# Six tiles of the adjacency matrix a round in place of seven, and the rest ahead of the product

**Profile.** One profiled execution on the slowest core, in us unless ns is written; L12 is line 12 of the kernel. 1 busy time (PEld: TensorE's weight loads), 2 busy tenths in 40 slices (PEclk: granted clock), 3 DMA queues, 4 the chain that ended last, 5 costly groups with the idle time before them and its releaser, 6 DMA issues.

```text
span 5690.3 us, 125144 instructions
## 1 busy us (share of the span) xinstructions
PE 3619.5 (64%) x25880; PEld 2385.7 (42%) x25881; DVE 3726.6 (65%) x15359; ACT 965.5 (17%) x2597; POOL 2816.0 (49%) x3351
## 2 busy tenths in 40 slices
PE   3655555564555555557717777768587787868877
PEld 1443344333444444443215555542355554423322
DVE  8866666669999999985625555542677775452233
ACT  2000000011111111110002222220355551000000
POOL 0677777756666666663777777740233330000000
PEclk9999999999999999998856777768899995579998
DMA  1111111144444444465628888887377775549776
GB/s 42 31 33 30 30 34 30 30 118 108 117 118 117 118 117 118 117 106 162 198 78 257 260 259 263 260 187 306 114 218 221 221 221 128 122 180 394 318 316 265
DMA packets 903703, 904.80 MB, mean 159 GB/s; under 512 B 336882, under 2 KB 805874, under 8 KB 903089
## 3 DMA queue, kind: packets, MB, share of 16 engines
q1 hardware_dynamic: 589452, 684.90, 38.2%
q0 software_dynamic: 92464, 100.07, 8.4%
q10 hardware_dynamic: 221664, 118.33, 7.1%
HBM read 644.83 MB, written 257.98 MB: 159 GB/s over the span
## 4 chain that ended last, share of the span: by engine, by line
PE 23%; DVE 20%; DMA 19%; POOL 17%; issue 16%; ACTq 2%; ACT 2%; DVEq 2%; SPq 0%; POOLq 0%
POOL slots L556 13%; DMA h_d<-WK 10%; DVE WK L1093 6%; PE ps L1859 5%; PE ps L2014 5%; DMA WK<-A_sd 5%; DVE WK L1088 3%; POOL F L602 3%; PE ps L1772 3%; DMA WK<-A_ds 2%; PE ps L1808 2%; PE ps L2028 1%; PE ps L2026 1%; DVE WK L1070 1%; PE ps L1739 1%
## 5 line engine op out<-in xcount | busy, mean ns | idle before, releaser
L602 POOL DMA_INDIRECT F<-p_d,srci x832 | 826.0, 993 | 221.9 <-issue 190.8
L556 POOL DMA_INDIRECT slots<-small x782 | 809.9, 1036 | 231.6 <-issue 231.6
L593 POOL DMA_INDIRECT F<-y_d,NR x832 | 805.4, 968 | 222.4 <-issue 191.5
L1859 PE MATMUL ps<-WK,xb 128*128 128x512 bf16 (+3 forms) x2100 | 515.1, 373 | 86.3 <-DMA WK<-A_sd 38.8
L1088 DVE SCALAR_TENSOR_TENSOR WK<-WK,ps 128x128 f32<-128x128 f32 x1407 | 481.8, 342 | 65.8 <-PE ps L1772 59.9
L1791 PE MATMUL ps<-WK 128*128 128x64 f32 x1664 | 408.6, 428 | 141.7 <-issue 99.9
L1715 PE MATMUL ps<-WK 25*128 25x25 f32 x1564 | 342.4, 384 | 236.6 <-DVE WK L906 236.6
L1772 PE MATMUL ps<-WK 128*128 128x128 bf16 x1407 | 185.8, 310 | 445.2 <-DVE WK L1093 445.2
L2014 PE MATMUL ps<-F,WK 128*128 128x64 bf16 x4224 | 401.0, 216 | 100.8 <-DVE WK L1070 38.3
L1715 PEld LDWEIGHTS ps<-WK 25*128 25x128 f32 x1564 | 336.9, 327 | 261.7 <-DVE WK L906 134.7
L1791 PEld LDWEIGHTS ps<-WK 128*128 128x128 f32 x1664 | 370.5, 328 | 164.1 <-issue 163.9
(11 more groups left out here) (388 smaller groups left out, 7515.8 us busy)
## 6 DMA issues: line engine op xcount, KB each, us to landing
WK<-A_sd SPq DMA_DIRECT2D x125, 832.0 KB, 7.8
WK<-A_sd SPq DMA_DIRECT2D x125, 768.0 KB, 7.7
WK<-dlrow_d SPq DMA_DIRECT2D x624, 128.0 KB, 3.2
A_sd<-WK SPq DMA_DIRECT2D x804, 64.0 KB
WK<-A_ds SPq DMA_DIRECT2D x50, 832.0 KB, 7.8
h_d<-WK ACTq DMA_DIRECT2D x208, 192.0 KB
WK<-h_d SPq DMA_DIRECT2D x208, 192.0 KB, 3.8
g_d<-WK POOLq DMA_DIRECT2D x208, 192.0 KB
```

Source lines behind the costliest of these rows:

```text
L556: nc.gpsimd.indirect_dma_start(out=slots, out_offset=bass.IndirectOffsetOnAxis(ap=idx[0:lanes, b, k:k + 1], axis=0), in_=rec[0:lanes, b, k ...
L593: nc.gpsimd.indirect_dma_start(out=l_y[:, n % 4, k, :], out_offset=None, in_=table, in_offset=bass.IndirectOffsetOnAxis(ap=yidx[:, n * H + ...
L602: nc.gpsimd.indirect_dma_start(out=pgr[:, n % 3, k, :], out_offset=None, in_=p_d, in_offset=bass.IndirectOffsetOnAxis(ap=srci[:, n * H + k ...
L1859: last = nc.tensor.matmul(ps[0:rows, c, 0:c_w], lhs, rows_in[:, j % 5, c_at - at:c_at - at + c_w], start=begin, stop=end)
```

**Old kernel.**

| what | us |
|---|---|
| median of 3 runs (5691.5 to 5698.89) | 5693.53 |
| the profiled execution, and its span | 5691.79, 5690.3 |
| gathers of Y in the build, first and last start | 1269.8, 2563.4 |
| gathers of P, first and last start | 2651.9, 3810.9 |
| product 0 on TensorE, start and length | 2645.71, 122.75 |
| busy: PE, DVE, ACT, POOL | 3619.5, 3726.6, 965.5, 2816.0 |

**Task.**

```python
edge_index = jnp.stack([src, dst])
x = _layernorm(x + _L0_gnn_ref(edge_type_12, edge_index, x, ...))   # mean of x[src] @ W[type] by dst and type
x = _layernorm(x + _L1_gnn_ref(x, edge_index, ...))
x = _layernorm(x + _L2_gnn_ref(x, src, dst, ...))                   # segment sums of x[src] by dst, x[dst] by src
x = _layernorm(x + _L3_gnn_ref(edge_index, x, ...))                 # sum of x[src] by dst
# in _L1: every edge has a row of its own
f = x[concat(self, src)]
dsum = segment_sum(f, concat(self, dst))
h = relu(bn(concat([f, dsum[concat(self, dst)]]) @ W_unite + b_unite))
```

**Modification.** A round of the build holds six tiles of A, in 208 rounds (1,248 tiles). The other 159 are made in 27 rounds by a new function on VectorE and TensorE, after P and before product 0, with their stores on SyncE and ScalarE. P is now stored to memory ahead of them, so the gathers of P start then; SyncE stores 18 of the gathered steps between the rounds. In a round, two one-hots now come before the first running sum.

```diff
-MA = 201
-AT = 7
+MA = MR
+AT = 6
+TILES = 1407
+REST_A = list(range(MA, (TILES + AT - 1) // AT))
+PG_REST = 2 * len(REST_A) // 3
...
@@ SyncE
-                        if q == 0 and n == 4:
-                            after(sp, "PrN")
-                            sp.dma_start(p_d..., NT_[1]...).then_inc(S("p_out"), 16)
...
-                            ahead = (n - 7) // 2
+                            ahead = PG_REST + (n - 7) // 2
...
+            after(sp, "PrN")
+            sp.dma_start(p_d..., NT_[1]...).then_inc(S("p_out"), 16)
+            for u in REST_A:
+                count = min(4, in_group(u))
+                at = load(sp, tab, u * AT, count, A_ROWS * NB - NP + NB - 1)
+                for k in range(count):
+                    sp.wait_ge(S("bl_acc"), u * AT + k + 1)
+                    sp.dma_start(block_at(A_sd_d, at[k]), b_acc[:, k, :]).then_inc(S(f"bl_out{k}"), 16)
+                past = u - REST_A[0] + 1
+                if past % 3 != 1:
+                    s = past // 3 * 2 - (past % 3 == 0)
+                    pg_store(s, s % 3, s // 3 + 1)
             for k in range(AT):
-                sp.wait_ge(S(f"bl_out{k}"), OUT_A)
+                sp.wait_ge(S(f"bl_out{k}"), OUT_A[k])
             product_rows(0, A_sd)
-            for s in range(PH // 2 - 3, LEAD):
+            for s in range(PG_REST + PH // 2 - 3, LEAD):
                 pg_store(s, s % 3, s // 3 + 1)
@@ VectorE, a round of the build
-                running(0)
                 if n is not None:
                     wait_count(dve, S("bl_mm"), ...)
-                for k in range(1, 4):
-                    hot(b_oS, slm, 2 * k - 2)
-                    hot(b_oS, slm, 2 * k - 1)
+                for k in range(3):
+                    hot(b_oS, slm, 2 * k)
+                    hot(b_oS, slm, 2 * k + 1)
                     running(k)
...
@@ VectorE, after P
+            def rest_of_A():
+                for n in REST_A + [REST_A[-1] + 1]:
+                    first = (n - MA) * AT
+                    if n <= REST_A[-1]:
+                        dve.wait_ge(S("bl_mm"), (n - 1) * 2)
+                    size = in_group(n) if n <= REST_A[-1] else 0
+                    for k in range(AT):
+                        for j in range(2 * k, min(2 * k + 2, 2 * size)):
+                            o, column = (b_oS, slm[:, MA * AT:]) if j < size else (b_oD, dlm2)
+                            last = V.tensor_scalar(o[...], iotab[:], column[...], None, ALU.is_equal)
+                            if j == 2 * size - 1:
+                                last.then_inc(S("bl_oh"), 1)
+                        if n > MA and k < in_group(n - 1):
+                            u = n - 1
+                            if k % 4 == 0:
+                                dve.wait_ge(S("bl_mm"), u * 2 + k // 4 + 1)
+                            dve.wait_ge(S(f"bl_out{k}"), u * 16)
+                            dve.wait_ge(S("bl_acc"), u * AT + k)
+                            V.scalar_tensor_tensor(out=b_acc[:, k, :], in0=b_acc[:, (k - 1) % AT, :], scalar=same2[...],
+                                                   in1=ps[...], op0=ALU.mult, op1=ALU.add).then_inc(S("bl_acc"), 1)
@@ ScalarE, after PrN
+            for u in REST_A:
+                if in_group(u) > 4:
+                    at = load(act, tab, u * AT + 4, AT - 4, A_ROWS * NB - NP + NB - 1)
+                    for k in range(4, AT):
+                        act.wait_ge(S("bl_acc"), u * AT + k + 1)
+                        act.dma_start(block_at(A_sd_d, at[k - 4]), b_acc[:, k, :]).then_inc(S(f"bl_out{k}"), 16)
@@ TensorE, between to_N("PrN") and product(0)
+            def rest_of_A():
+                for n in REST_A:
+                    pe.wait_ge(S("bl_oh"), n + 1)
+                    size = in_group(n)
+                    for k in range(size):
+                        if k % 4 == 0:
+                            pe.wait_ge(S("bl_acc"), n * AT - AT + min(k + 4, AT))
+                        last = nc.tensor.matmul(ps[...], b_oS[...], b_oD[...], start=True, stop=True)
+                        if k in (3, size - 1):
+                            last.then_inc(S("bl_mm"), 1)
+                pe.wait_ge(S("bl_acc"), TILES)
```

More of the change, by code:

```diff
@@ L61 @@
 H = 4
-LAST = MA * AT - 1
+LAST = TILES - 1
 ASIZE = P * NP
@@ L69 @@
 OUT_Y = MR // 4 * 64
-OUT_A = MA * 16
+OUT_A = [(TILES - k + AT - 1) // AT * 16 for k in range(AT)]
+PG_REST = 2 * len(REST_A) // 3
 PARAMS = ["L0_gnn_bias", "L1_gnn_b_unite", "L1_gnn_g1", "L1_gnn_be1", "L1_gnn_b_gconv", "L1_gnn_g2",
@@ L348, in build @@
         tab = RW[D:D + 1, 0:3 * NT].bitcast(i32)
+        dlm2, same2 = (small[:, k * 160:k * 160 + TILES - MA * AT] for k in range(2))
         pairs, dwords = words[:, 0:4 * P], words[:, 4 * P:4 * P + STEPS_D]
@@ L486, in tile_rows, with in_group @@
                 held[0] = [None] * (2 * (at - first) if isinstance(first, int) else 0) + list(rows)
+        def in_group(n):
+            return min(AT, TILES - n * AT)
         def tile_row(n):
@@ L707, in rounds @@
                             wait_count(sp, S("odeg"), n - 4)
-                        if q == 0 and n == 4:
-                            after(sp, "PrN")
-                            sp.dma_start(p_d.rearrange("(b p) d -> p b d", p=P), NT_[1].rearrange("p (b d) -> p b d", d=D)).then_inc(S("p_out"), 16)
                         sp.dma_start(arow[:, j % 5, 0:w], adj[bass.ds((i * PB + j // 2) * P, P), at:at + w]).then_inc(S(f"arow{j % 5}"), 16)
                         if q == 0 and j % 2 and n >= 7:
-                            ahead = (n - 7) // 2
+                            ahead = PG_REST + (n - 7) // 2
                             pg_store(ahead, ahead % 3, ahead // 3 + 1)
@@ L764, in _ @@
             held = [None]
+            after(sp, "PrN")
+            sp.dma_start(p_d.rearrange("(b p) d -> p b d", p=P), NT_[1].rearrange("p (b d) -> p b d", d=D)).then_inc(S("p_out"), 16)
+            for u in REST_A:
[8 more added lines that the diff above has]
+                    pg_store(s, s % 3, s // 3 + 1)
             for k in range(AT):
-                sp.wait_ge(S(f"bl_out{k}"), OUT_A)
+                sp.wait_ge(S(f"bl_out{k}"), OUT_A[k])
             product_rows(0, A_sd)
-            for s in range(PH // 2 - 3, LEAD):
+            for s in range(PG_REST + PH // 2 - 3, LEAD):
                 pg_store(s, s % 3, s // 3 + 1)
@@ L1064, in _ @@
             link(V.memset(epsc[:], EPS))
+            V.tensor_copy(dlm2, dlm[:, MA * AT:TILES])
+            V.tensor_copy(same2, same[:, MA * AT:TILES])
             mark(V.memset(b_acc[:, AT - 1, :], 0.0), "consts2")
@@ L1095, in hot @@
                             last.then_inc(S("bl_oh"), 1)
-                running(0)
                 if n is not None:
                     wait_count(dve, S("bl_mm"), (n - 1) * 2 if not isinstance(n, int) or n > 1 else 0)
-                for k in range(1, 4):
-                    hot(b_oS, slm, 2 * k - 2)
-                    hot(b_oS, slm, 2 * k - 1)
+                for k in range(3):
+                    hot(b_oS, slm, 2 * k)
+                    hot(b_oS, slm, 2 * k + 1)
                     running(k)
-                hot(b_oS, slm, 6)
                 hot(b_oD, dlm, 0)
-                running(4)
                 hot(b_oD, dlm, 1)
-                hot(b_oD, dlm, 2)
                 if x is not None:
@@ L1111, in build @@
                     V.tensor_scalar(l_oDT[:, b % 2, :], l_row[:, b % 2, :], pcol[:], None, ALU.is_equal).then_inc(S("l0_tr"), 1)
-                running(5)
+                running(3)
                 if y is not None:
@@ L1118, in build @@
                                     l_oT[:, y4 % 2].unsqueeze(2).to_broadcast([P, H, 3, R]), ALU.mult).then_inc(S("l0_sel"), 1)
+                hot(b_oD, dlm, 2)
                 hot(b_oD, dlm, 3)
-                hot(b_oD, dlm, 4)
+                running(4)
                 if y is not None:
@@ L1124, in build @@
                     V.tensor_reduce(l_w[:, y4 % 2, :], l_g.rearrange("p k j r -> p k (j r)"), AX.X, ALU.add).then_inc(S("l0_w"), 1)
-                running(6)
+                hot(b_oD, dlm, 4)
                 hot(b_oD, dlm, 5)
-                hot(b_oD, dlm, 6)
+                running(5)
                 if x is not None:
@@ L1139, in _ @@
             link(V.memset(cols[:], 0.0))
+            def rest_of_A():
[7 more added lines that the diff above has]
+                            o, column = (b_oS, slm[:, MA * AT:]) if j < size else (b_oD, dlm2)
+                            last = V.tensor_scalar(o[:, n % 2, j % size * P:(j % size + 1) * P], iotab[:],
+                                                   column[:, first + j % size:first + j % size + 1], None, ALU.is_equal)
+                            if j == 2 * size - 1:
[6 more added lines that the diff above has]
+                            dve.wait_ge(S("bl_acc"), u * AT + k)
```

(13 more changed lines are left out.)

**After the run.** Faster: a run takes 2.3% less time than it did.

The changed kernel takes 5562.21 us (median of 4 runs, 5553.49 to 5566.87) against 5692.51 us before (4 runs beside it): ratio 0.9769, 95% interval 0.9752 to 0.9786, 130 us less.

A forecast was written before the change was run, and what follows sets the result against it. VectorE was taken to set the build's pace, GpSimd close behind. Build -178, the 159 tiles +130 and the wait after the product -86 sum to -134 us: 5560 us, range 5515 to 5610 us.

The forecast's parts named there:

- the rest: 159 tiles ahead of the product, 27 rounds of about 4.5 us: some 122 us plus about 8 us, 130 us more.
- the round: Build round on VectorE: falls from 6.17 to 5.26 us, with GpSimd's free pace of 5.05 us just under it.
- a wait for TensorE: End of a build round on VectorE: 0.32 us, to go once two one-hots precede the first running sum.
- the build's tail: After the build's steady rounds: about 50 us becomes about 15 us, within the build's roughly 178 us less.
- the wait after the product: VectorE idle 91.96 us before the edge stage; 12 gathered steps left instead of 30 saves about 86 us.
- The way to a slower kernel: Stores of A keep build rounds at 6.17 us and the rest takes 200 us: about 5780 us; slower 0.04.

**Why the prediction was right.**

**The cause.** The change makes the kernel 130 us faster (5692.51 to 5562.21 us) by two things. One is the order in a round: with six tiles and the first running sum put back ahead of the one-hots the kernel took 5645.98 us, 84 us more. The other is that GpSimd gathers P under the 159 tiles: with P stored late again and no gathers beside them it took 5650.15 us, 88 us more. The two don't add up to 130 us, as the order is worth more with six tiles than with seven: the new order alone, in rounds of seven tiles, took 5648.38 us against 5698.02 us beside it, 50 us less. Step by step it comes out: the order gives 50 us, moving the tiles then gives nothing (5650.15 us), and the gathers under them give 88 us. The tiles themselves only change places: the build ends 162.5 us earlier, of which the order is a part, and the rest takes 112 us ahead of the product.

**Right: the round.** It was put at 6.17 - 0.59 (one tile) - 0.32 (a wait) = 5.26 us and takes 5.25 us on average over 900 us of the build, with VectorE busy for 899.87 of them. GpSimd's free pace of 5.05 us was the floor just under it, and was not reached.

**Wrong in it: the name of the wait.** The prediction called it a wait for TensorE, as the row of the trace does. With seven tiles and only VectorE's copy of the round's factors moved five instructions ahead, the round fell from 6.15 to 5.93 us and the kernel by 38 us; with the whole new order at seven tiles it fell to 5.91 us and by 49.6 us. So most of it, with seven tiles, was VectorE waiting for its own copy. TensorE was nearly as late: with the copy moved it still held about a quarter of the rounds, by 8.5 us in 900. The first sum waited for two signals that came at almost the same time, and the trace names one. The number held since the one-hots put in front cover both: over 900 us of the changed build no wait of VectorE is named. With six tiles in the old order the trace itself names the copy, for 52.7 us in 159 rounds.

**Wrong in size: the build's tail.** 201 rounds of 6.17 us and a tail of 50 us were to become 208 rounds of 5.26 us and a tail of 15 us. These terms make 181 us, and the prediction wrote 178; it is 162.5 us. The steady rounds give what was forecast, 201 x 6.15 - 208 x 5.25 = 144 us against 146; the tail gives some 18 us in place of 35. The last eight rounds take 7.7 us each after the change, with waits of up to 4.79 us for the broadcast row, a transfer that one of the round's one-hots reads. Before the change the last rounds, which held no tiles, waited for it too, 12.1 us in all. So the tail of before was read as the price of rounds without tiles, while those rounds are slow in themselves.

The traces say where to look. From 2342 to 2400 us, after the change, the DMA engines are 96% busy and move 82 GB/s; from 2200 to 2300 us they are 52% busy and move 125 GB/s. What grew is the gathers of Y: 965 packets take 75.2% of the 16 engines over 58 us, 0.72 us each, where 2,432 took 15.5% over 100 us, 0.10 us each. Before the change it is 0.72 us in the last rounds too (643 packets, 76.5%, 2527 to 2565 us). Counted from the reference's edges (its default seed), 800 of the 832 tiles for layer 0 hold edges, so the last 8 of the 208 rounds are empty; their gathers begin at 2339 us, where the slow stretch does. The kernel gathers row 0 of its table for every empty slot. That reading one row over and over makes these gathers slow would fit this, but no run tried it.

**Wrong in size, the other way: the rest.** The 159 tiles were forecast to take 122 + 8 us ahead of the product; they take 112 us. A round settles at 3.7 us (2517.59, 2521.34, 2525.05 us), close to six sums and twelve one-hots at 0.59 us a tile, so once under way neither the stores nor GpSimd hold it; the 4.5 us forecast for it was too much. Four waits in the first rounds, whose releaser the trace doesn't name, cost 6.1 us in all; with no gathers beside the tiles such waits are down to 0.3 us, and the product begins 7 us earlier (2587.85 us against 2595.23). The two misses, 15.5 us in the build and 18 us here, cancel, and that is luck.

**Right: the wait after the product.** VectorE stood idle 91.96 us behind the dense steps, as SyncE had 30 gathered steps left to store behind the product; with 12 left it is 5.28 us, 87 us less against 86 forecast. With P stored late again it was back at 98.19 us. This term needs an idle engine, not a faster one: GpSimd had nothing else to do while the 159 tiles were made.

**The way to a slower kernel** was that stores of A hold the round at 6.17 us. They don't: from 1400 to 2300 us, in rounds of 5.25 us, VectorE waits for none.

By the start of the edge stage the kernel is 136.9 us ahead, against 134 forecast. At the end of the profiled span it is 127.7 us; the cause of that loss is open. That the total comes so near the forecast rests on the round and the wait after the product, which were right, and on the two misses that cancel.

**What to carry to other kernels.**

Read what stands directly behind an engine's own small result: an instruction that waits for the signal of the one before it on the same engine costs some 0.2 to 0.4 us here, and two unrelated instructions put between them hide it. Moving the wait to another pair gains little: with the copy moved straight behind the last sum the six-tile round stayed at 5.65 us. When work must be done somewhere, do it where another engine has a long queue of its own that the next stage will wait for: of the 112 us that the tiles take ahead of the product, 86 us come back behind it. And price the last rounds of a loop from their own rows, not from the steady ones, and see whether they hold any work: eight of the 208 rounds here seem to hold none.

**What the runs showed of the hardware.**

A signal from VectorE to itself is not free. In the six-tile kernel with the old order VectorE's copy of the round's factors ends at 2003.29 + 0.16 = 2003.45 us and the sum that reads it starts at 2003.74, 0.29 us later; a round on, the gap is 2009.48 - 2009.07 = 0.41 us. The Trainium skill's page "Perfetto Trace Analysis", section "DVE / Act Engine Instruction", puts the reported end at the acknowledged write, with the signal's spreading still to come; the gaps agree with it.

TensorE's granted clock was 0.50 (1.2 GHz) from 1400 to 2300 us, in the build, in the profiled execution of that kernel and 1.00 (2.4 GHz) in those of the other six-tile kernels, and the time of the build doesn't show it: the round was 5.65 us at 0.50, and 5.65 us at 1.00 with the copy moved. Nor does the whole time: the four executions of that kernel took 5642.95 and 5648.17 us at a mean clock of 0.78, and 5645.13 and 5646.84 us at 0.88. The changed kernel, too, took 5566.87 and 5553.49 us at 0.78, and 5564.25 and 5560.17 us at 0.88 to 0.89; so the mean clock differs between executions of one and the same kernel. Six matmuls take 0.82 us at either level by the timeline of TensorE. At 0.50:

```profile
2007.90 0.82 PE L1821 MATMUL ps<-WK 128*128 128x128 bf16 x6 [1.37 <-DVE WK L1112]
```

At 1.00, in the changed kernel:

```profile
2006.32 0.82 PE L1819 MATMUL ps<-WK 128*128 128x128 bf16 x6 [1.07 <-DVE WK L1112]
```

The ends of matmuls are modelled in the trace, so the round and the time are the better witnesses. In the execution at 0.50 the clock was already 0.55 in the stretch from 1270 to 1300 us, where TensorE was busy for 7.08 of 30 us; in the profiled execution of the changed kernel the same stretch, 7.05 us busy, had 1.00. What set it was not tried.
